# Attention hybrid on one core: centring matrix on TensorE, reciprocal on ScalarE, seven spread transfers, maxima placed by load

**Profiler page.** How to read it: one execution, slowest core, us unless ns; L and a number is a source line. 1 busy time by engine, 2 the same in 40 slices (tenths; PEclk the granted TensorE clock), 3 DMA queues, 4 the chain that set the end, 5 groups by cost and what they waited for, 6 DMA issues and landing times. The chain is left out here.

```text
span 6938.2 us, 130381 instructions
## 1 busy us (share of the span) xinstructions
PE 6357.1 (92%) x50102; PEld 2418.2 (35%) x50102; DVE 5095.7 (73%) x9427; ACT 4241.3 (61%) x9488; POOL 4828.9 (70%) x3347
## 2 busy tenths in 40 slices
PE   5999999999999999999999999999999997999999
PEld 1333333333333333333333333333333333444443
DVE  5877777777777777777777777777777772666665
ACT  2566666666666666666666666666666664666665
POOL 2777777777777777777777777778788785223332
PEclk8999999999999999999999999999999998999999
DMA  2111111111111111111111111111111102333443
GB/s 38 22 36 36 36 36 36 36 36 36 36 36 36 27 36 36 32 35 36 36 36 36 36 36 36 36 33 33 30 33 31 35 22 60 103 105 104 107 106 93
DMA packets 300489, 312.50 MB, mean 45 GB/s; under 512 B 218216, under 2 KB 275952, under 8 KB 295776
## 3 DMA queue, kind: packets, MB, share of 16 engines
q1 hardware_dynamic: 282976, 252.78, 15.2%
q0 software_dynamic: 16896, 51.40, 3.7%
HBM read 162.23 MB, written 77.18 MB: 35 GB/s over the span
## 5 line engine op out<-in xcount | busy, mean ns | idle before, releaser
L556 DVE TENSOR_REDUCE part_max<-bank 128x1 f32<-128x448 f32 x5600 | 3155.2, 611 | 738.9 <-PE bank L756 728.1
L710 ACT ACTIVATE probs<-bank 128x392 f32<-128x392 f32 x6400 | 2725.7, 501 | 1428.3 <-PE bank L763 1416.4
L756 PE MATMUL bank<-ks,qs 96*128 96x448 f16 x5600 | 2037.1, 364 | 401.3 <-DMA ks<-parts 273.9
L466 POOL TENSOR_TENSOR psum<-probs 128x784 f32<-128x784 f32 x1024 | 1915.4, 1871 | 635.3 <-ACT probs L710 618.8
L469 POOL TENSOR_TENSOR psum<-psum,probs 128x784 f32<-128x784 f32 x1024 | 1917.8, 1873 | 149.5 <-POOL psum L466 2.2
L763 PE MATMUL bank<-qs,ks 98*128 98x392 f16 x6400 | 1940.9, 334 | 49.4 <-ACT probs L710 39.8
L775 PE MATMUL bank<-probs,vs 128*32 128x392 f32 x12288 | 1623.3, 517 | 7.1 <-DVE psum L616 5.0
L777 PE MATMUL bank<-psum,ones 128*32 128x392 f32 x4096 | 1609.6, 517 | 0.0
L756 PEld LDWEIGHTS bank<-ks,qs 96*128 96x128 f16 x5600 | 545.8, 97 | 1566.4 <-DVE part_max L556 827.8
L763 PEld LDWEIGHTS bank<-qs,ks 98*128 98x128 f16 x6400 | 618.2, 98 | 858.2 <-ACT probs L710 538.9
L1085 ACT ACTIVATE h<-l_bank,xin 128x392 f32<-128x392 f32 x1024 | 637.9, 673 | 416.2 <-PE l_bank L1179 416.2
(11 more groups left out here) (147 smaller groups left out, 5276.9 us busy)
## 6 DMA issues: line engine op xcount, KB each, us to landing
xin<-in_x_dram SPq DMA_DIRECT2D x64, 784.0 KB, 8.6
xs<-x_dram SPq DMA_DIRECT2D x512, 98.0 KB, 2.5
xpk<-in_x_dram SPq DMA_DIRECT2D x64, 392.0 KB, 12.8
feat<-xn POOLq DMA_DIRECT2D x32, 784.0 KB, 6.2
t_dram<-t SPq DMA_DIRECT2D x32, 784.0 KB, 3.4
x_dram<-xn SPq DMA_DIRECT2D x32, 784.0 KB, 5.0
res<-t_dram SPq DMA_DIRECT2D x256, 98.0 KB, 2.6
out_dram<-fin POOLq DMA_DIRECT2D x256, 98.0 KB, 2.8
```

What stands on the lines that cost most here:

```text
L466: gp.tensor_tensor(into, one, two, ALU.add).then_inc(sum_part, 1)
L556: v.tensor_reduce(part_max[:, b, m:m + 1], m_bank[place.bank()][:, 0:MW], AX.X, ALU.max).then_inc(m_used, 1)
L710: s.activation(probs[:, held(c, k), :], s_bank[n % 3][:, 0:2 * QW], ACT.Exp, scale=scale).then_inc(p_ready, 1)
L756: mm(m_bank[place.bank()][:, 0:MW], qs[par][0:KS, b * P:(b + 1) * P], ks[par][0:KS, m * MW:(m + 1) * MW], start=True, stop=True).then_inc( ...
```

**Old kernel.**

| | before |
|---|---|
| median of 3 runs | 6934.01 us (6933.82 to 6938.52) |
| profiled execution, its time | 6940.09 us |
| profiled execution, its span | 6938.2 us, mean granted clock 0.961 |
| busy over the span | PE 6357.1, DVE 5095.7, ACT 4241.3, POOL 4828.9 us |
| busy in 2000 to 3800 us, attention | PE 1643.47, DVE 1386.45, ACT 1130.12, POOL 1417.00 us |
| busy in 6000 to 6938 us, experts | PE 930.32, DVE 576.38, ACT 562.91, POOL 279.68 us |

**Computes.**

```python
x = x + conv3x3(groupnorm(x, 32 groups), sign(weight))
t = tokens(x)                              # (32, 3136, 64)
n = layernorm(t)                           # over the 64 channels
Q, K, V = n @ W_q, n @ W_k, n @ W_v        # 32 wide
a = softmax(Q @ K.T / sqrt(32)) @ V
t = t + (a @ W_o + b_o + n)
n = layernorm(t)
w = softmax(mean(n, axis=0) @ Wr + br)     # 8 experts, mean over the images
t = t + sum over e of w[e] * expert_e(n)   # three layers with batch norms and relu
```

**Patch.** Five things change. The layer norms' mean matmul takes a matrix `centre` = identity minus the block mean, so that its output is the value less its mean; VectorE's subtraction goes, and ScalarE squares the output and copies it to SBUF. The reciprocal of the row sums is Exp(-Ln(sum)) on ScalarE (kind "den") in place of two reciprocals of VectorE, and the two remaining operations of "divide" stay there. The four pieces of queries and keys have another order of partitions and columns in `parts`, and go out in seven transfers (three of the queries, four of the keys) in place of nine. The places of the maxima between two value visits are shared out by a table of what the other work costs VectorE and TensorE, mixed with the even shares. Many constants of the timeline have new values.

```diff
-PARTS = 9
+PARTS = 7
-SUM_LAG, APPLY_LAG, REST_LAG = 2.7, 2.81, 10.88
-GATHER_AFTER, PROJECT_AFTER, DIVIDE_AFTER, DIVIDE_STEP = -0.19, 2.75, 0.1, 0.73
-STATS_AT, STATS_STEP, PAD_AT, PAD_STEP = 75.86, 2.15, 117.81, 18.09
-PREPARE_AT = (0.39, 2.59, 5.85, 7.59, 11.39, 13.86, 17.16, 25.86, 29.36, 32.79, 36.09, 40.12)
-NORMS_AT = (73.7, 76.5, 79.78, 83.31, 85.67, 88.75, 98.15, 105.7)
-PROJ_AT, SPREAD_AFTER = 6.12, 5.89
-VALUES_AT = (50.8, 58.67)
-BORDER, LAST_MAX = 58.0, -5.16
-ROW_AFTER = (1.2, 2.2, 3.02, 3.46)
-FETCH_AT, STORE_AT = 52.59, 125.04
+SUM_LAG, APPLY_LAG, REST_LAG = 3.01, 2.05, 10.03
+GATHER_AFTER, PROJECT_AFTER, DEN_AFTER, DIVIDE_AFTER, DIVIDE_STEP = 0.35, 2.81, 1.62, 2.2, 1.0
+STATS_AT, STATS_STEP, PAD_AT, PAD_STEP = 75.86, 2.22, 113.16, 17.71
+PREPARE_AT = (2.85, 4.17, 7.39, 10.01, 13.79, 15.48, 17.59, 27.42, 30.81, 34.37, 37.44, 41.12)
+NORMS_AT = (73.7, 77.39, 80.89, 83.42, 85.8, 88.91, 98.61, 106.04)
+PROJ_AT, SPREAD_AFTER = 4.69, 1.85
+VALUES_AT = (47.38, 60.3)
+BORDER, LAST_MAX = 58.0, -0.59
+ROW_AFTER = (0.96, 1.94, 3.2, 3.46)
+FETCH_AT, STORE_AT = 49.79, 139.81
...
+WORK = {"score": (0.0, 0.165), "value": (0.0, 0.66 * TURN + 0.22), "rest": (0.48, 0.1), "project": (0.0, 0.85), "divide": (0.33, 0.0),
+        "stats": (0.53, 0.0), "moments": (0.8, 0.0), "pair": (0.5, 0.25), "shift": (0.2, 0.0), "conv": (0.48, 2.0), "mean": (0.0, 0.66),
+        "var": (0.0, 0.66), "proj": (0.48, 0.5), "values": (1.8, 1.0)}
+MAX_WORK, BALANCE = (0.53, 0.19), 0.6
-    places = []
     for a, b in spans:
-        share = round(count * (b - first) / (last - first)) - len(places)
+        there = [WORK.get(kind, (0.0, 0.0)) for at, _, kind, _ in order if a <= at < b]
+        loads.append([sum(w[e] for w in there) for e in range(2)])
+    rate = (sum(w[0] for w in loads) + count * MAX_WORK[0]) / (sum(w[1] for w in loads) + count * MAX_WORK[1])
+    even = [count * (b - a) / (last - first) for a, b in spans]
+    shares = [(rate * w[1] - w[0]) / (MAX_WORK[0] - rate * MAX_WORK[1]) for w in loads]
+    shares = [max(BALANCE * m + (1 - BALANCE) * n, 0.0) for m, n in zip(shares, even)]
+    shares = [m * count / sum(shares) for m in shares]
+    places, total = [], 0.0
+    for (a, b), m in zip(spans, shares):
+        total += m
+        share = round(total) - len(places)
...
-ACT_LAG = 0.41
+ACT_LAG = 0.28
...
-        parts = sb("parts", [P, 2, HALF], F16)
+        parts = sb("parts", [P, QC, 2, QW], F16)
...
-                        q_hi, k_hi, q_lo, k_lo = (slice(j * U, (j + 1) * U) for j in range(4))
-                        for j, part in enumerate((q_hi, q_lo, q_hi)):
+                        q_lo, k_both, k_hi, q_hi = slice(0, U), slice(U, 3 * U), slice(2 * U, 3 * U), slice(3 * U, P)
+                        for j, part in enumerate((q_hi, q_hi, q_lo)):
+                            sp.dma_start(qs[par][j * U:(j + 1) * U, 0:S], parts[part].rearrange("u c h i -> u (c h i)")).then_inc(qk_ready, 16)
+                        for to, part in ((slice(0, 2 * U), k_both), (slice(2 * U, KS), k_hi)):
                             for h in range(2):
-                                sp.dma_start(by_chunk(qs[par], slice(j * U, (j + 1) * U))[:, h], parts[part, h, :].rearrange("p (c i) -> p c i", i=QW)).then_inc(qk_ready, 16)
-                        for j, part in enumerate((k_hi, k_hi, k_lo)):
-                            sp.dma_start(ks[par][j * U:(j + 1) * U, 0:S], parts[part].rearrange("p h n -> p (h n)")).then_inc(qk_ready, 16)
+                                sp.dma_start(ks[par][to, h * HALF:(h + 1) * HALF].rearrange("u (c i) -> u c i", i=QW), parts[part, :, h, :]).then_inc(qk_ready, 16)
...
+                v.tensor_tensor(centre[:], ident[:], block[:], ALU.subtract)
...
-                            v.tensor_tensor(piece(xn, q), piece(tres, q), xb[:, 0:CW], ALU.subtract).then_inc(x_used, 1)
...
-                        if n < 2:
-                            half = slice(n * QW // 2, (n + 1) * QW // 2)
-                            v.reciprocal(rden[:, half], xb[:, QW + half.start:QW + half.stop]).then_inc(divided, 1)
-                            return
...
-                        v.tensor_tensor(piece(xn2, q), piece(t2[:, par, :], q), xb[:, 0:CW], ALU.subtract).then_inc(x_used, 1)
...
-                            act.wait_ge(x_used, place.x(place.x_use + 1))
-                            s.activation(sq[:, q % 2, :], piece(xn, q), ACT.Square).then_inc(sq_ready, 1)
+                            act.wait_ge(mean_done, im.count(CH, q + 1))
+                            s.activation(sq[:, q % 2, :], xb[:, 0:CW], ACT.Square).then_inc(sq_ready, 1)
+                            s.activation(piece(xn, q), xb[:, 0:CW], ACT.Copy).then_inc(x_used, 1)
...
+                    elif kind == "den":
+                        c, = a
+                        den = rden[:]
+                        act.wait_ge(proj_done, im.count(QC, c + 1))
+                        s.activation(den, xb[:, QW:2 * QW], ACT.Ln).then_inc(den_ready, 1)
+                        act.wait_ge(den_ready, im.count(2 * QC, 2 * c + 1))
+                        s.activation(den, den, ACT.Exp, scale=-1.0).then_inc(den_ready, 1)
...
-                            mm(xb[:, 0:CW], block[:], piece(tres, q), start=True, stop=True).then_inc(mean_done, 1)
+                            mm(xb[:, 0:CW], centre[:], piece(tres, q), start=True, stop=True).then_inc(mean_done, 1)
```

More of the change, by code:

```diff
@@ L99, in beside_visit, with max_places @@
     return -int((edge - at) // VISIT) * VISIT + edge + 0.03
-def max_places(first, last, count):
+WORK = {"score": (0.0, 0.165), "value": (0.0, 0.66 * TURN + 0.22), "rest": (0.48, 0.1), "project": (0.0, 0.85), "divide": (0.33, 0.0),
+        "stats": (0.53, 0.0), "moments": (0.8, 0.0), "pair": (0.5, 0.25), "shift": (0.2, 0.0), "conv": (0.48, 2.0), "mean": (0.0, 0.66),
+        "var": (0.0, 0.66), "proj": (0.48, 0.5), "values": (1.8, 1.0)}
+MAX_WORK, BALANCE = (0.53, 0.19), 0.6
+def max_places(order, first, last, count):
     edge = (VALUE_AFTER + VISIT_AT) % VISIT
@@ L107, in max_places @@
     spans = list(zip(marks, marks[1:]))
-    places = []
+    loads = []
     for a, b in spans:
-        share = round(count * (b - first) / (last - first)) - len(places)
+        there = [WORK.get(kind, (0.0, 0.0)) for at, _, kind, _ in order if a <= at < b]
[9 more added lines that the diff above has]
+        share = round(total) - len(places)
         early = max(share - DOOR, 0)
@@ L135, in timeline @@
         order.append((at, stage, "project", (c,)))
-        order += [(at + DIVIDE_AFTER + DIVIDE_STEP * n + lag, stage, "divide", (c, n)) for n in range(4)]
+        order.append((at + DEN_AFTER, stage, "den", (c,)))
+        order += [(at + DIVIDE_AFTER + DIVIDE_STEP * n, stage, "divide", (c, n)) for n in range(2)]
     for n, (kind, q) in enumerate((("mean", 0), ("mean", 1), ("var", 0), ("mean", 2), ("var", 1), ("mean", 3), ("var", 2), ("var", 3))):
@@ L154, in timeline @@
     order += [(FETCH_AT, "normalize", "fetch", ()), (STORE_AT, "norms", "store", ())]
+    others = sorted(order, key=lambda entry: entry[0])
     for first, count, start, end, stage in ((0, ahead * MR, border, SLOT - LAST_MAX, "prepare"), (before * MR, KB - before * MR, 0.5, border - 6, "attend")):
-        places = max_places(start, end, count * MC)
+        places = max_places(others, start, end, count * MC)
         for b in range(first, first + count):
@@ L248, in slot @@
             if stages[stage] is not None:
-                x_use = x_uses.get((stage, "project", args[:1]) if kind == "divide" else (stage, kind, args))
+                x_use = x_uses.get((stage, "project", args[:1]) if kind in ("den", "divide") else (stage, kind, args))
                 place = Place(m_total[0], uses.get((stage, kind, args)), after.get((stage, kind, args)), x_use, x_total[0])
@@ L271, in sem @@
             return ctx.enter_context(nc.semaphore(name))
-        block, pair = sb("block", [P, P]), sb("pair", [P, P])
+        block, pair, centre = sb("block", [P, P]), sb("pair", [P, P]), sb("centre", [P, P])
         eps5, pad_eps, turned_to = sb("eps5", [P, 1]), sb("pad_eps", [P, 1]), sb("turned_to", [P, 1])
@@ L277, in attention_phase @@
         qk_st = sb("qk_st", [P, 4, U])
-        wq_st, wk_st = (qk_st[:].rearrange("p (a n) u -> p n a u", n=2)[:, n] for n in range(2))
+        wq_st, wk_st = qk_st[:, 0:4:3, :], qk_st[:, 1:3, :]
         wv_st = sb("wv_st", [P, 2, U])
@@ L342, in attention_phase @@
         qk_ready = sem("qk_ready")
-        s_done, p_ready, o_done, o_saved, proj_done, divided = (sem(n) for n in ("s_done", "p_ready", "o_done", "o_saved", "proj_done", "divided"))
+        s_done, p_ready, o_done, o_saved, proj_done, den_ready, divided = (sem(n) for n in ("s_done", "p_ready", "o_done", "o_saved", "proj_done", "den_ready", "divided"))
         mean2_done, sq2_ready, var2_done, rstd2_ready, xn2_ready, feat_ready = (
@@ L346, in attention_phase @@
```

(38 more changed lines are left out.)

**Predicted.** The prediction took TensorE as the limit in the steady stretch. Savings of 1.3 + 0.8 + 1.7 = 3.8 us per image, times 32 images, gave 122 us: 6934 - 122 = 6812 us, between 6710 and 6915.

**Outcome.** Faster: a run takes 3.9% less time than it did.

The kernel after takes 6662.34 us (median of 4 runs, 6657.76 to 6679.13), against 6936.08 us before, now the median of four runs: a ratio of 0.961, 95% interval 0.9592 to 0.9628, or 274 us less. Its profiled execution has a span of 6664.5 us, 273.7 us shorter.

The account below looks back on a forecast made before the run.

Parts of the forecast that it names:

- The wait for the transfer of the keys: TensorE's wait before an image's first maximum matmul, 8.8 us per image; most was to stay, as row transfers go first.
- a first maximum two scores later: In the first span of the maxima, the new sharing puts the first behind two scores: 0.8 us more cover per image.
- The transfers' number: On SyncE's queue, two fewer query and key transfers at about 0.65 us each save 1.3 us of the wait per image.
- VectorE's relief: VectorE loses reciprocals and mean subtractions, about 16 us per image; TensorE's 3.4 us wait for it halves, saving 1.7 us.
- The route to slower: ScalarE's new work delays score exponentials, 0.5 us per chunk and piece, 8 us per image, ending near 7070 us; slower: 0.10.

**Why the prediction was wrong.**

Forecast was 6812 us, 122 us less than before, with a range that ended at 6710; measured were 6662 us, 274 less. The direction was right, and so was the choice of the largest wait. Its steps are judged one by one.

**The wait for the transfer of the keys: wrong by a factor of more than three, and the failing step.** The prediction saw that SyncE issues the sixth row group's transfers (eight of them, with the row maxima of four blocks) ahead of the spread of queries and keys and took from that, "so most of the wait stays". It counted 2.1 us per image: 1.3 for two issues fewer and 0.8 for a first maximum two scores later. TensorE's wait for the keys fell by 7.1 us per image, 221 us of the 274; the later first maximum gave 1.2 us of the 8.1 in the image whose trace was followed step by step. What it passed over is when the row transfers come. It read 32 of them, merged into one entry of 91.54 us, as a queue busy until 3066.6 us, where the last eight took 4.88 us from 3061.71. They wait for the row's maxima, and the change moves those: sharing by load ends the last block of the group at place 37.55 in place of 41.96. The transfers then run while the last projection matmul of queries and keys is being made, not after it. That is the main cause of the measured gain: with only the maxima of an image's own slot spread evenly again the changed kernel took 6842 us, and 180 us were gone; and with nothing but those eight transfers put behind the spread the former kernel took 6735 us, 199 us less. All of these kernels start the spread 2.5 to 2.8 us after the last projection when the row transfers are out of its way, and 8.5 to 9.1 us when they aren't. The order of the two entries on the queue was read rightly; that an entry ahead costs only if it is still being issued, or not yet ready, when the next one could start, was left out.

The Trainium skill, "DMA: Bandwidth & Descriptors", section "Anatomy of one DMA — SWDGE (gpsimd) path", says of DMA engines that "any semaphore wait happens on the issuing sequencer before dispatch". By that a transfer whose own data are there still stands behind one whose aren't. The trace agrees: before, VectorE had written the last of `parts` at 3060.71 us, but the eight row transfers ahead of the spread began only at 3061.71. The other 4.9 us, until the spread left at 3066.63, are the issue of these eight.

**TensorE's busy time and its clock: left out, 91 us.** The sum counted idle time only, and TensorE's busy time fell by 91.2 us with the same 50,102 matmuls. About half of that is the clock: behind the former kernel's 31 waits of 8.5 to 9.8 us the next 6 us had 0.57 of the full clock in the mean (0.50, 1.2 GHz, in the image that was followed), in the changed kernel 0.82, which by estimate gives back some 45 us. The other half goes with the work taken off VectorE: with that work put back in the changed kernel, TensorE was busy 6293 us without the clock's share, in place of 6232 us; the former kernel has 6277. By what mechanism stays open. The Trainium skill, "TensorE: Matmul & The Clock Gate", section "HAM oscillation — how this bites in real kernels", describes waits for a transfer that return in every turn of a loop and make each next group of matmuls start at the lower clock. The trace before agrees, with 0.50 to 0.71 behind every one of its 31 waits.

**The transfers' number: about right by the clock on the wall, not by its reason.** 1.3 us per image, 42 us in all, were forecast for two transfers fewer. With the nine transfers and their layout put back the changed kernel took 6692 us, 30 us more. But the wait for the keys grew only 5 us in its trace; the new layout's keys land about 1 us later after their issue, which takes back most of what the fewer issues give. That the forecast came near the 30 us is luck, as far as the trace shows.

**VectorE's relief: the named wait was right, the net wasn't.** Forecast was half of the 3.4 us per image by which TensorE waits for maxima, 1.7 us. That wait fell from 119.5 to 67.9 us, 1.6 us per image. But new waits for VectorE and ScalarE of 53.7, 24.5 and 21.6 us stand beside it in the new order, where one of 25.1 us is gone, and all idle time other than the keys' grew by 38.8 us. Still, with the reciprocals and subtractions back on VectorE the changed kernel took 6756 us, 94 us more, without the wait for the keys: TensorE then waited 122.8 us for the bank that the division gives back, and was busy 30 us longer. So at the new places the relief is needed. The parts don't add: the moved row transfers alone give 199 us and the even shares take 180, while putting the nine transfers back costs 30 and VectorE's work 94.

**The route to slower** was that ScalarE's logarithms, exponentials and copies hold up score exponentials, 8 us per image. It hardly came: TensorE's wait for them rose from 39.8 to 54.7 us, 0.5 us per image.

**What to carry to other kernels.**

When several producers share one in-order queue of transfers, ask for each entry ahead of the critical one when its data are ready, and not only where it stands: moving an uncritical entry behind the critical one, or making its data a few microseconds earlier, can be worth more than fewer or larger transfers. Price a long wait of TensorE with the slow stretch behind it, here some 2.6 us on 8.8 in the mean, by estimate. Don't put all of a fall in busy time down to the clock: read the granted clock behind all the waits and not behind one. And when places are shared out anew, follow what each place releases, down to the queue that the bottleneck waits for.

**What the runs showed of the hardware.**

A shorter wait doesn't give the clock back in proportion: with waits of 8.8, 6.6, 3.1 and 1.7 us in the mean, the 6 us behind them had 0.57, 0.59, 0.70 and 0.82 of the clock (the kernel before, even shares, the row group moved, the kernel after). Nor does the wait's length alone decide: with the row group moved, two waits of 2.6 us were followed by 0.50 and by 1.00. And fewer issues didn't mean earlier data: four key transfers landed 4.2 to 4.5 us after their issue where three landed in 3.3 to 3.4.
